# A graph layer with sorted and scattered edge groups: 224 sorted groups for 208, and edge tiles transposed two at a time

### What is the reference?

```python
h = jnp.maximum(_layernorm(x, axis=-1), 0.0)
row, col = src, dst
edge_in = jnp.concatenate([h[col], edge_attr], axis=1)
flow_out = segment_sum(mlp2(edge_in, Wo1, bo1, Wo2, bo2) * (row < col)[:, None], row)
flow_in  = segment_sum(mlp2(edge_in, Wi1, bi1, Wi2, bi2) * (row > col)[:, None], row)
flow = jnp.concatenate([flow_in, flow_out], axis=1)
out = x + mlp2(flow, Wn1, bn1, Wn2, bn2)      # mlp2: relu(relu(h@W1+b1)@W2+b2)
```

### Which lines change?

The direction mask is stored once an edge rather than twice. Two neighbouring tiles (2 x 64 features) are turned in one transpose, so a group takes two transposes in place of four, and the doubling copy on ScalarE (`pair`) goes. Out of PSUM, VectorE writes the masked attributes in partitions 64 to 127, in two instructions (one for the even tiles, one for the odd), and after it ScalarE copies the plain ones to partitions 0 to 63, also in two. The weights that meet them are outward, and inward less outward. A further batch of 16 sorted groups is added, with another spacing.

```diff
-SPACING = (3,) + 5 * (3.63,) + (5,)
-SIZES = 6 * (32,) + (16,)
+SPACING = (3,) + 6 * (3.4,) + (3.75,)
+SIZES = 6 * (32,) + 2 * (16,)
...
-dir_rows = dram("dir_rows", (sh.blocks * P, 2 * GROUP), U8)
+dir_rows = dram("dir_rows", (sh.blocks * P, GROUP), U8)
...
+                (keep["w_split"][0:FEAT, :], Wo1[FEAT:2 * FEAT, :]), (keep["w_split"][FEAT:P, :], Wi1[FEAT:2 * FEAT, :]),
...
+                nc.vector.tensor_tensor(keep["w_split"][FEAT:P, :], keep["w_split"][FEAT:P, :],
+                                        keep["w_edge"][FEAT:P, :], ALU.subtract)
...
-        ps_t = ps("ps_t", [P, 512])
+        ps_t = ps("ps_t", [P, 2 * P])
...
+        def by_tile(row, odd):
+            return row.rearrange("f (u o e) -> f u o e", u=2, e=P)[:, :, odd, :]
...
     # SyncE: edges of group i
-                    sp.wait_ge(paired_made, i - 3)
+                    sp.wait_ge(transposed, i - 3)
...
-                for d in range(2):
-                    sp.dma_start(dir_sb[d * FEAT:(d + 1) * FEAT, r, :],
-                                 dir_rows[group:group + 1, d * GROUP:(d + 1) * GROUP]
-                                 .to_broadcast([FEAT, GROUP])).then_inc(keys_in[r], 16)
+                sp.dma_start(dir_sb[:, r, :], dir_rows[group:group + 1, :].to_broadcast([P, GROUP])
+                             ).then_inc(keys_in[r], 16)
...
     # VectorE: choose(n)
-                nc.vector.tensor_tensor(maskedT[:, n % 2, :], ps_t[:], dir_sb[:, n % 4, :],
-                                        ALU.mult).then_inc(maskedT_made, 1)
+                for odd in range(2):
+                    came = slice(odd * FEAT, (odd + 1) * FEAT)
+                    last = nc.vector.tensor_tensor(
+                        by_tile(maskedT[FEAT:P, n % 2, :], odd),
+                        ps_t[came, :].rearrange("f (u e) -> f u e", e=P),
+                        by_tile(dir_sb[came, n % 4, :], odd), ALU.mult)
+                last.then_inc(maskedT_made, 1)
...
     # TensorE
                     pe.wait_ge(maskedT_made, b + 1)
+                    pe.wait_ge(plain_made, b + 1)
...
-                    nc.tensor.matmul(ps_h[:], keep["w_edge"][:], maskedT[:, b % 2, :], start=True, stop=False)
+                    nc.tensor.matmul(ps_h[:], keep["w_split"][:], maskedT[:, b % 2, :], start=True, stop=False)
...
-                    pe.wait_ge(paired_made, a + 1)
+                    pe.wait_ge(edges_in[a % 4], turns(a))
                     if a >= 1:
-                        pe.wait_ge(maskedT_made, a)
-                    for t in range(TILES):
+                        pe.wait_ge(plain_made, a)
+                    for u in range(2):
                         last = nc.tensor.transpose(
-                            ps_t[:, t * P:(t + 1) * P],
-                            paired[:, a % PAIREDS, t, :, :].rearrange("p d f -> p (d f)"), ident[:])
+                            ps_t[:, u * P:(u + 1) * P],
+                            edges_sb[:, a % 4, 2 * u:2 * u + 2, :].rearrange("p t f -> p (t f)"), ident[:])
...
     # ScalarE
-            def pair(n):
-                act.wait_ge(edges_in[n % 4], turns(n))
-                if n >= PAIREDS:
-                    act.wait_ge(transposed, n - PAIREDS + 1)
-                act.activation(paired[:, n % PAIREDS, :, :, :], edges_sb[:, n % 4, :, :].unsqueeze(2)
-                               .to_broadcast([P, TILES, 2, FEAT]), ACT.Copy).then_inc(paired_made, 1)
-            pair(0)
+            def plain(n):
+                act.wait_ge(transposed, n + 1)
+                act.wait_ge(maskedT_made, n + 1)
+                for odd in range(2):
+                    last = act.activation(by_tile(maskedT[0:FEAT, n % 2, :], odd),
+                                          ps_t[odd * FEAT:(odd + 1) * FEAT, :]
+                                          .rearrange("f (u e) -> f u e", e=P), ACT.Copy)
+                last.then_inc(plain_made, 1)
             for i in range(N + 5):
                 a, b, c, d, e = (i - k for k in range(5))
-                if plan.at(i + 1):
-                    pair(i + 1)
+                if plan.at(b):
+                    plain(b)
```

More of the change, by code:

```diff
@@ L53 @@
 SAMES = 5
-PAIREDS = 2
 BOTHS = 3
@@ L267, in gnn_kernel @@
             "w_edge": sb("w_edge", [P, HID]),
+            "w_split": sb("w_split", [P, HID]),
             "w_second": sb("w_second", [P, 2 * FEAT]),
@@ L385, in prepare @@
         rows_u = dst_i[:].bitcast(U16).rearrange("q b (k e) -> q b k e", k=2)
-        dirs_from = sums.shape[1] - 2 * NB * GROUP // (4 * FEAT)
+        dirs_from = sums.shape[1] - NB * GROUP // (4 * FEAT)
         dirs = sums[:, dirs_from:, :].rearrange("p j f -> p (j f)").bitcast(U8).rearrange(
-            "p (b k e) -> p b k e", k=2, e=GROUP)
+            "p (b e) -> p b e", e=GROUP)
         assert dirs_from >= 82 + SORTED * TILES // FEAT
@@ L466, in prepare @@
         block = ctx.enter_context(nc.Block())
-        N_WEIGHTS = 14
+        N_WEIGHTS = 16
         N_CONST = 9
@@ L526, in _ @@
                                  rows_u.rearrange("q b k e -> q b (k e)")).then_inc(rows_stored, 16)
-                    sp.wait_ge(dirs_made, 2 * NB)
-                    sp.dma_start(dir_rows.rearrange("(b q) k -> q b k", q=P),
-                                 dirs.rearrange("q b k e -> q b (k e)")).then_inc(rows_stored, 16)
+                    sp.wait_ge(dirs_made, NB)
+                    sp.dma_start(dir_rows.rearrange("(b q) e -> q b e", q=P), dirs).then_inc(rows_stored, 16)
             clear_tables(sp, keep["zeros"], pieces, tables_zeroed, EARLY + PER_STEP * steps, len(pieces))
@@ L643, in directions @@
                     act.wait_ge(fields_made, 1)
[L644 to L647, removed]
+                act.activation(dirs[:, b, :].rearrange("q (t p) -> q t p", t=TILES),
+                               out_r[:, b, :].rearrange("q (p t) -> q t p", t=TILES),
+                               ACT.Copy, scale=-1.0, bias=1.0).then_inc(dirs_made, 1)
             def out_column(b):
@@ L925, in edge_phase @@
         col = sb("col", [P, 4, 2 * TILES])
-        paired = sb("paired", [P, PAIREDS, TILES, 2, FEAT])
         onehot = sb("onehot", [P, 2, GROUP], BF16)
@@ L966, in edge_phase @@
         col_made = sem("col_made")
-        paired_made = sem("paired_made")
+        plain_made = sem("plain_made")
         onehot_made = sem("onehot_made")
@@ L1151, in _ @@
                 if front:
-                    dve.wait_ge(keys_in[r], 3 * turns(i))
+                    dve.wait_ge(keys_in[r], 2 * turns(i))
                     if plan.scatters(i):
@@ L1312, in _ @@
             pe.wait_ge(maskedT_made, N)
+            pe.wait_ge(plain_made, N)
             nc.tensor.transpose(ps_t[0:1, 0:P], found1[:], ident[:]).then_inc(found_tr, 1)
```

### What does the profiler show before the change?

How to read it: one execution, slowest core, us unless ns; L and a number is a source line. 1 busy time by engine, 2 the same in 40 slices (tenths; PEclk the granted TensorE clock), 3 DMA queues, 4 the chain that set the end, 5 groups by cost and what they waited for, 6 DMA issues and landing times. The chain is left out here.

```text
span 4754.5 us, 120189 instructions
## 1 busy us (share of the span) xinstructions
PE 4241.1 (89%) x35383; PEld 3563.0 (75%) x35383; DVE 3738.6 (79%) x14871; ACT 3025.4 (64%) x6323; POOL 3786.9 (80%) x2349
## 2 busy tenths in 40 slices
PE   4588889999999999999999999999999999999965
PEld 3366668887778888778887878887788788888753
DVE  7466678877788888888888878888888888888865
ACT  5688886666666666666666766666666665555222
POOL 5388888888888888888888888888888888888860
PEclk8799999999999999999999999999999999999987
DMA  7788787777677777777767777767777776667567
GB/s 276 251 149 149 147 161 137 132 134 130 122 145 134 135 131 128 142 133 134 133 131 136 137 128 137 135 123 147 133 129 135 129 141 117 119 114 122 78 132 253
DMA packets 1081823, 674.89 MB, mean 142 GB/s; under 512 B 732592, under 2 KB 960821, under 8 KB 1078844
## 3 DMA queue, kind: packets, MB, share of 16 engines
q1 hardware_dynamic: 622520, 540.92, 41.6%
q0 software_dynamic: 331296, 79.09, 26.2%
q10 hardware_dynamic: 127370, 47.16, 4.0%
HBM read 493.24 MB, written 173.48 MB: 140 GB/s over the span
## 5 line engine op out<-in xcount | busy, mean ns | idle before, releaser
L1421 POOL DMA_INDIRECT flow<-flow_sb,slot_u x2296 | 3696.0, 1610 | 740.2 <-issue 640.8
L1233 PE MATMUL ps_s<-tile_sb,hot 128*128 128x193 bf16 x14988 | 1510.1, 248 | 166.2 <-DVE hot L1119 109.2
L1233 PEld LDWEIGHTS ps_s<-tile_sb,hot 128*128 128x128 bf16 x14988 | 1287.3, 99 | 237.7 <-DVE hot L1119 173.9
L1119 DVE TENSOR_SCALAR hot<-count,offset 128x768 bf16<-128x768 uint16 (+5 forms) x3278 | 1089.2, 391 | 9.1 <-PE ps_s L1233 3.8
L1271 PE MATMUL ps_z<-w_second,hidden 128*128 128x128 f32 x6256 | 873.4, 283 | 98.2 <-ACT hidden L1362 97.6
L1271 PEld LDWEIGHTS ps_z<-w_second,hidden 128*128 128x128 f32 x6256 | 773.1, 194 | 126.5 <-ACT hidden L1362 124.5
L1281 PE MATMUL ps_h<-maskedT,w_edge 128*128 128x512 f32 x1564 | 831.8, 614 | 15.6 <-DVE maskedT L1127 15.1
L1127 DVE TENSOR_TENSOR maskedT<-ps_t,dir_sb 128x512 f32<-128x512 f32 x782 | 533.9, 683 | 356.0 <-PE ps_t L1291 347.8
L1362 ACT ACTIVATE hidden<-ps_h 128x512 f32<-128x512 f32 x782 | 460.3, 589 | 377.0 <-PE ps_h L1284 375.1
L1161 DVE SCALAR_TENSOR_TENSOR same<-keys_sb,col,tri 128x128 f32<-128x128 uint16 x2296 | 668.3, 344 | 13.1 <-DMA keys_sb<-row_keys 9.4
L1347 ACT ACTIVATE both<-ps_z 128x512 f32<-128x512 f32 x782 | 458.4, 586 | 343.3 <-PE ps_z L1271 336.1
(11 more groups left out here) (135 smaller groups left out, 3834.9 us busy)
## 6 DMA issues: line engine op xcount, KB each, us to landing
keys_sb<-row_keys SPq DMA_DIRECT2D x574, 256.0 KB
edges_sb<-in_edge_attr SPq DMA_DIRECT2D x782, 128.0 KB
order_sb<-order_keys SPq DMA_DIRECT2D x208, 256.0 KB
dir_sb<-dir_rows SPq DMA_DIRECT2D x1564, 32.0 KB
stash<-in_order ACTq DMA_DIRECT2D x208, 196.0 KB
tile_sb<-stash SPq DMA_DIRECT2D x104, 392.0 KB
flow<-flow_sb,slot_u POOLq DMA_INDIRECT x2296
keys_sb<-row_keys SPq DMA_DIRECT2D x208, 128.0 KB
```

The costliest lines, as they stand in the source:

```text
L1119: nc.vector.tensor_scalar(hot[:, u % HOT, needed], keep["count"][:, needed], offset[:, c % 2, at:at + 1], None, ALU.is_equal).then_inc(hot ...
L1233: last = nc.tensor.matmul(ps_s[:, q % 3, side * SPAN:(side + 1) * SPAN], hot[:, u % HOT, b * P:(b + 1) * P], tile_sb[:, unit["lot"] % FIN, ...
L1421: pool.indirect_dma_start(out=tables[c], out_offset=bass.IndirectOffsetOnAxis(ap=slot_u[:, k % FLOWS, t:t + 1], axis=0), in_=flow_sb[:, k ...
```

### How fast was the old version?

| what | before |
| --- | --- |
| time, median of 3 runs | 4752.52 us (4751.34 to 4755.73) |
| the profiled execution: time, span | 4756.57 us, 4754.5 us |
| busy over the span: TensorE, VectorE, ScalarE, GpSimd | 89%, 79%, 64%, 80% |
| busy in 1200 to 3200 us (two stretches of 1000) | TensorE 937.73 + 951.49; VectorE 822.07 + 822.31; ScalarE 673.21 + 672.43; GpSimd 841.04 + 841.09 us |
| busy in 4000 to 4300 us | TensorE 286.99; VectorE 252.21; ScalarE 166.40; GpSimd 252.46 us |
| busy in 4300 to 4600 us | TensorE 273.78; VectorE 266.61; ScalarE 107.92; GpSimd 232.14 us |
| one-hot products `ps_s` (L1233) | x14988, 1510.1 us |
| ordering products `ps_o` (L1253), sums `ps_f` (L1302) | x3328, 352.0 us; x4592, 576.6 us |
| transposes `ps_t` (L1291) | x3128, 472.8 us |
| one-hots `hot` (L1119) | x3278, 1089.2 us |

### Faster or slower?

Run time went up by 9.8%.

| | before | after |
| --- | --- | --- |
| time, median of 4 runs | 4751.93 us (4747.43 to 4755.73) | 5217.1 us (5209.76 to 5226.41) |
| ratio, 95% interval | | 1.098 [1.096, 1.1001] |
| span of the profiled execution | 4754.5 us | 5217.0 us |
| busy: TensorE, VectorE, ScalarE, GpSimd | 4241.1, 3738.6, 3025.4, 3786.9 us | 4327.4, 4124.8, 3270.9, 3645.0 us |
| positions (groups) finished in 1200 to 3200 us | 360 | 335 |

The forecast was a gain of 62 us; the kernel lost 465. TensorE is 86 us busier, and 376 us longer idle (5217.0 - 4327.4 against 4754.5 - 4241.1).

The account below looks back on a forecast made before the run. GpSimd's scatters were taken as the bound, with TensorE close to full: 123 us less gives about 4630 us, and roughly half given back to TensorE's waits gives 4690 us, range 4625 to 4775.

Parts of the forecast that it names:

- The copy would make TensorE wait 1.5 us once a sorted group: Mid edge phase: ScalarE's copy, behind its signs, stands between transpose and first product; TensorE waits 1.5 us about once a sorted group.
- half of GpSimd's gain would go: Edge phase: roughly half of the 123 us taken off GpSimd was expected to be given back.
- strongest way to the other side: Waits come in full, 336 us, mostly absorbed by 109 us saved and roughly 200 us TensorE idle; near 4780 us; slower 0.24.
- GpSimd is the bound: Mid edge phase: GpSimd never pauses, 1043 scatters filling 2000 us, with TensorE busy 95% and VectorE 82%.
- 64 fewer scatters of 1.917 us are worth 123 us: Scatter path: sixteen groups leave it, 123 us off GpSimd, giving about 4630 us if the rest follows.
- Half of the transposes save 236 us: TensorE, mid edge phase: half of 3128 transposes go, 236 of 473 us; net about 109 us less after added work.
- The two-part mask and copy cost 0.15 us a group on each engine: VectorE's 683 ns masking and ScalarE's 621 ns pairing each become two instructions, an estimated 0.15 us more a group on both.

Follow-up runs that it names:

- the copy beside the path: Changed kernel, ScalarE's copies made from loaded edges into an unread tile, plain attributes left out of the product: 4865.28 us; with 208 sorted groups 4719.53 us.

### Why was the prediction wrong?

The main cause: the copy of the plain attributes on ScalarE moved into a loop that every group has to run through before the next may begin. TensorE's first product waits for the copy, the copy waits for VectorE's masks, the masks for the transposes, and those stand behind the previous product on TensorE and need the one transposition buffer free. Before, the doubling copy on ScalarE worked from loaded edges one group ahead and hardly waited (3.9 us in 2000). With the copies made from other data into a tile that nobody reads, at the same place in ScalarE's order and with the plain attributes left out of the product, the changed kernel took 4865 us in place of 5217 us; with the 208 sorted groups of before 4720 us in place of 5039 us. So the copy's place in the loop costs 352 and 320 us (the kernel before: about 4755 us).

What made the loop long is ScalarE's order. Once a sorted group, two ordering copies, the issue of a store and two signs stand ahead of the copy, and two more signs at another position; in one turn of the first kind the masks were ready 4.6 us before the copy began, and the turn took 7.9 us against 4.4 to 4.8 us for its neighbours. Moving only the signs behind the copy gave 4937 us, 280 us less, so the order of the signs is most of what the loop costs; taking the copy out of the loop altogether gave 72 us more.

Three lines that the points below use: the four transposes of a group before, the two after, and the stall of the first product in the middle of the phase after.

```profile
2405.15 0.60 PE L1291 MATMUL ps_t<-ident,paired 128*128 128x128 f32 x4
```

```profile
452.15 0.38 PE L1299 MATMUL ps_t<-ident,edges_sb 128*128 128x128 f32 x2
...
2415.49 1.10 PE L1289 MATMUL ps_h<-maskedT,w_split 128*128 128x512 f32 x2 [1.75 <-issue]
```

Point by point:

- **The copy would make TensorE wait 1.5 us once a sorted group, and half of GpSimd's gain would go.** This is the step that failed. The place, the engine and the cause were right, and a stall of 1.75 us in place of 1.5 shows in the middle of the trace. But the half had no working behind it, and the wait was larger: TensorE's idle time ahead of the first product rose by 471 us (15.6 to 486.6), 2.1 us a sorted group, where 224 times 1.5 us is 336. In the early stretch each sorted group brings two stalls, 2.41 and 0.95 us. And the forecast in effect priced the wait as a delay of one product alone, which the slack around it would partly swallow; TensorE's idle time over the span rose by 376 us instead. Idle time swallows a wait only if work can run ahead. Here the transposes of the next group come behind the waiting product, so mask, copy and everything fed by them are late too. The early stretch shows it: with TensorE only 73% busy (290 of 400 us) it finished 34 groups in 200 us instead of 40 to 43. The prediction's strongest way to the other side took the waits in full, but ended at 4780 us because it set TensorE's idle time and the saved transposes against them.
- **GpSimd is the bound, and 64 fewer scatters of 1.917 us are worth 123 us.** This failed too, at a smaller price. GpSimd was full, but TensorE was at 94% beside it. With the larger sorted share and new spacing alone the kernel took 4813 us, 1.25% more than before: TensorE got 91 us more busy time and reached 97% in the middle, and late, where 519 one-hot units fall on 54 positions, GpSimd idles behind it. Spacing that batch over 71 positions gave 4794 us.
- **Half of the transposes save 236 us.** Mis-sized: two transposes take 0.38 us in the timeline where four take 0.60, so 0.22 us for each of 782 groups, 172 us. With 208 sorted groups and the copy beside the path, the transposes took 302.3 us in place of 472.8, and TensorE's busy time was 114 us lower.
- **The two-part mask and copy cost 0.15 us a group on each engine.** About right: 2 x 423 ns in place of 683, and 2 x 374 ns in place of 621. It doesn't set the end: with this work kept, 208 sorted groups and the copy beside the path, the kernel was 37 us faster than before, in one run.

Both parts together lost 465 us; the split transposes alone lost 284 and the larger sorted share alone 58. The 123 us that remain are not settled. With the copy beside the path the sorted share costs 146 us (4865 against 4720) rather than 58, so part of it is not the loop. The traces show where: from 200 to 3600 us the sorted share puts the kernel before 4 positions ahead (631 against 627), but the kernel with the copy beside the path 8 behind (623 against 631); in 3600 to 4200 us, where the one-hot units are crowded, the two lose 16 and 19. VectorE is a candidate, at 90% in the middle of the kernel with 224 groups (1801 of 2000 us), but it is at 89% in the one with 208, and no run tested it.

Why the copy waits for the masks: both read the same transposed tile. The Trainium skill, PSUM — Partial Sum Buffer, section "PSUM bank collisions raise a hardware error", says that two engines may not touch one bank in the same quarter of the partitions at once, reads included. The traces show only the order that the program keeps (in one turn the masks ended at 453.43 us and the copy began behind them), and no run here tried the two at once. A second transposition buffer, which would let the next transposes run ahead of the copy, was not tried either.

### What carries over to other kernels?

Before moving work from a run-ahead copy to a place between two products, draw the loop: what does its result release, and does that release the next turn's input? If so, price the whole turn, with everything that stands ahead of it in each engine's order, and let no idle time absorb it. Here a second engine at 94% beside the saturated one left nothing to win from relieving the first, since the relief put work on the second.

### What did the runs show of the hardware?

The granted TensorE clock fell together with the pace: 0.89 in 400 to 800 us, where TensorE was 73% busy, against 0.98 before, where it was 85% busy (341 of 400 us). In one early turn TensorE stood almost idle for 2.4 us (456.5 to 458.9 us) ahead of the first product; the granted clock was still 1.00 until 459.8 us, then 0.50 to 0.52 until 462.5 us, which is the lower of its two levels (1.2 and 2.4 GHz), and 1.00 again from 463.6 us. In between, the eight sums of the scattered messages took 1.81 us; in the turn before they took 1.00 us. In the middle of the phase the clock was back at 0.99. So this added to the early loss. The cost of it alone was not measured; TensorE's busy time, for the same 35,146 instructions, was 84 us longer than with the copy beside the path (4327.4 against 4243.7 us), in which the lower clock has a share that no run separates.
